# Field interactions with the layout transposed: plain float32 products of contraction 64

## The edit

The samples now lie along the free dimension, 512 to a tile, and the numbers of two fields lie on the 128 partitions, one field on each half. The host lays out the inputs so and puts the output back in order. Each step does two plain float32 matmuls of contraction 64, one with the weights and the sender on partitions 0 to 63, one on 64 to 127; each gives the 128 outputs of two pairs for 512 samples, in its own bank. VectorE multiplies both banks by one slab of two receiving fields (960 such operations in all); 64 steps of another kind ("inner") do this in two operations of 64 partitions x 512. There are 1,024 steps, 2,048 matmuls, four PSUM slots of two banks, and eight store buffers of 16 KB per partition. The stores (248, of 2 MB, each one stretch of HBM) are issued by SyncE, the loads by ScalarE. There are 8 loads of weights of about 1 MB and 64 loads of x of 512 KB. The splits, the transposes and their copies are gone, and all loops are unrolled. All lines of the kernel before are replaced; the diff shows the core of the lines added.

```diff
+FIELDS = 32
+DIM = 64
+P = 2 * DIM
+COLS = 512
+SLABS = FIELDS // 2
+QUADS = SLABS // 2
+
+def fields_of_slab(m):
+    return (2 * m, 2 * m + 1) if m % 2 == 0 else (2 * m + 1, 2 * m)
+
+def plan():
+    steps = []
+    for k in range(QUADS):
+        if k % 2:
+            steps.append(("inner", k))
+        steps += [("two", 4 * k, 4 * k + 2, m) for m in range(2 * k + 2, SLABS)]
+        steps.append(("two", 4 * k, 4 * k + 1, 2 * k + 1))
+        steps += [("two", 4 * k + 3, 4 * k + 1, m) for m in range(2 * k + 2, SLABS)]
+        if k % 2 == 0:
+            steps.append(("inner", k))
+    return steps
...
+STORE_BLOCKS = 8
+STORES = BLOCKS // STORE_BLOCKS
+LOAD_SLABS = 2
+LOADS = SLABS // LOAD_SLABS
...
+    PSUM_SLOTS = 4
+    STORE_SLOTS = 8
...
+        w_t = ctx.enter_context(nc.sbuf_tensor("w_t", [P, W_PAIRS * DIM], fp32))
+        x_t = ctx.enter_context(nc.sbuf_tensor("x_t", [P, SLABS, COLS], fp32))
+        store_ring = ctx.enter_context(nc.sbuf_tensor("store_ring", [P, STORE_SLOTS * STORE_BLOCKS * COLS], fp32))
+        products = ctx.enter_context(nc.psum_tensor("products", [P, PSUM_SLOTS, BANKS * COLS], fp32))
...
+        @block.sync
+            for t in range(TILES):
+                for s in range(STORES):
+                    slot = store_slot(t, s)
+                    last = max(o for o in range(N_STEPS) if first_block[o] < (s + 1) * STORE_BLOCKS)
+                    sp.wait_ge(step_done, t * N_STEPS + last + 1)
+                    at = slot * STORE_BLOCKS * COLS
+                    sp.dma_start(out_dram[t, s], store_ring[:, at:at + STORE_BLOCKS * COLS]) \
+                        .then_inc(stored[slot], 16)
...
+        @block.scalar
+            def load_w(c):
+                at = slice(c * W_LOAD_PAIRS * DIM, (c + 1) * W_LOAD_PAIRS * DIM)
+                act.dma_start(w_t[:, at], w_dram[c]).then_inc(w_loaded[c], 16)
+            def load_x(t, g):
+                if t:
+                    act.wait_ge(step_done, (t - 1) * N_STEPS + load_free[g] + 1)
+                act.dma_start(x_t[:, g * LOAD_SLABS:(g + 1) * LOAD_SLABS, :].rearrange("p m b -> p (m b)"),
+                              x_dram[t, g]).then_inc(x_loaded[g], 16)
...
+        @block.vector
+                    if q == 0 and stores_before(t, s):
+                        dve.wait_ge(stored[store_slot(t, s)], 16 * stores_before(t, s))
...
+                    dve.wait_ge(step_ready, t * N_STEPS + o + 1)
+                    at = (store_slot(t, s) * STORE_BLOCKS + q) * COLS
+                    if step[0] == "inner":
+                        for h, m in enumerate((2 * step[1] + 1, 2 * step[1])):
+                            last = nc.vector.tensor_tensor(
+                                store_ring[half(h), at:at + COLS], products[half(h), slot, h * COLS:(h + 1) * COLS],
+                                x_t[half(h), m, :], ALU.mult)
+                    else:
+                        last = nc.vector.tensor_tensor(
+                            store_ring[:, at:at + 2 * COLS].rearrange("p (q b) -> p q b", q=2),
+                            products[:, slot, :].rearrange("p (q b) -> p q b", q=2),
+                            x_t[:, step[3]:step[3] + 1, :].to_broadcast([P, 2, COLS]), ALU.mult)
+                    last.then_inc(step_done, 1)
...
+        @block.tensor
+                    if so_far >= PSUM_SLOTS:
+                        pe.wait_ge(step_done, so_far - PSUM_SLOTS + 1)
...
+                    for h, sender in enumerate((lower, upper)):
+                        at = W_WINDOWS[o][h] * DIM
+                        last = nc.tensor.matmul(products[:, slot, banks[h] * COLS:(banks[h] + 1) * COLS],
+                                                w_t[half(h), at:at + P], x_t[half(h), sender // 2, :],
+                                                start=True, stop=True)
+                    last.then_inc(step_ready, 1)
...
+    x_laid = x[:, fields, :].reshape(tiles, COLS, LOADS, LOAD_SLABS, P).transpose(0, 2, 4, 3, 1)
+    w_laid = _np.stack([w[side] for side in W_SIDES]).reshape(2, W_LOADS, W_LOAD_PAIRS, DIM, DIM) \
+        .transpose(1, 0, 4, 2, 3)
...
+    args.append(nc.dram_tensor("out_laid", (tiles, STORES, P, STORE_BLOCKS * COLS),
+                               _mybir.dt.from_np(_np.dtype("float32")), kind="ExternalOutput").ap())
+    laid = _np.asarray(r.results[0]["out_laid"]).reshape(tiles, STORES, 2, DIM, STORE_BLOCKS, COLS)
+    out = _np.empty((batch, PAIRS, DIM), laid.dtype)
+    out[:, PAIR_ORDER, :] = laid.transpose(0, 5, 1, 4, 2, 3).reshape(batch, PAIRS, DIM)
```

More of the change, by code:

```diff
@@ new lines, with block_pairs, pair_index @@
+STEPS = plan()
+def block_pairs(step):
+    if step[0] == "inner":
+        k = step[1]
+        return [((4 * k + 2, 4 * k + 3), (4 * k, 4 * k + 1))]
+    return [tuple((i, j) for j in fields_of_slab(step[3])) for i in step[1:3]]
+BLOCK_PAIRS = [pairs for step in STEPS for pairs in block_pairs(step)]
+BLOCKS = len(BLOCK_PAIRS)
+assert BLOCKS == PAIRS // 2
+def pair_index(i, j):
+    return i * (2 * FIELDS - i - 1) // 2 + j - i - 1
+PAIR_ORDER = [pair_index(i, j) for pairs in BLOCK_PAIRS for i, j in pairs]
@@ new lines, with weight_columns @@
+assert sorted(PAIR_ORDER) == list(range(PAIRS))
+def weight_columns():
+    sides, windows = ([], []), []
+    for step in STEPS:
+        if step[0] == "inner":
+            k = step[1]
+            windows.append((len(sides[0]) - 1, len(sides[1])))
+            sides[0].append(pair_index(4 * k, 4 * k + 1))
+            sides[1].append(pair_index(4 * k + 2, 4 * k + 3))
+        else:
+            windows.append((len(sides[0]), len(sides[1])))
+            for side, pairs in zip(sides, block_pairs(step)):
+                side.extend(pair_index(i, j) for i, j in pairs)
+    return sides, windows
@@ L26, in field_interaction_kernel @@
+W_SIDES, W_WINDOWS = weight_columns()
+W_PAIRS = len(W_SIDES[0])
+assert W_PAIRS == len(W_SIDES[1]) == PAIRS // 2
+W_LOADS = 8
+W_LOAD_PAIRS = W_PAIRS // W_LOADS
+STORE_BLOCKS = 8
+STORES = BLOCKS // STORE_BLOCKS
+LOAD_SLABS = 2
+LOADS = SLABS // LOAD_SLABS
 def field_interaction_kernel(nc: bass.Bass, x_dram: bass.AP, w_dram: bass.AP, out_dram: bass.AP):
     fp32 = mybir.dt.float32
-    fp32r = mybir.dt.float32r
     ALU = mybir.AluOpType
-    P = 128
-    BATCH, FIELDS, DIM = x_dram.shape
-    PAIRS = w_dram.shape[0]
@@ L34, in field_interaction_kernel @@
[L34 to L48, removed]
@@ L51, in field_interaction_kernel @@
[L51 to L74, removed]
@@ L75, in field_interaction_kernel @@
[L75 to L137, removed]
+    TILES = x_dram.shape[0]
+    N_STEPS = len(STEPS)
+    BANKS = 2
+    PSUM_SLOTS = 4
+    STORE_SLOTS = 8
+    first_block, n = [], 0
+    for step in STEPS:
+        first_block.append(n)
+        n += len(block_pairs(step))
@@ new lines, in slabs_read, with store_slot @@
+    def slabs_read(step):
+        if step[0] == "inner":
+            return {2 * step[1], 2 * step[1] + 1}
+        return {step[3], step[1] // 2, step[2] // 2}
+    load_free = [max(o for o, s in enumerate(STEPS) if any(m // LOAD_SLABS == g for m in slabs_read(s)))
+                 for g in range(LOADS)]
+    w_load_end = [max((max(w) + 2 - 1) // W_LOAD_PAIRS for w in W_WINDOWS[:o + 1]) for o in range(N_STEPS)]
+    w_load_end = [min(e, W_LOADS - 1) for e in w_load_end]
+    def store_slot(t, s):
+        return (t * STORES + s) % STORE_SLOTS
@@ L189, in w_t_half, with half @@
[L189 to L200, removed]
+        def half(h):
+            return slice(h * DIM, (h + 1) * DIM)
@@ L203, in _ @@
         @block.sync
         def _(sp):
[L205 to L225, removed]
@@ L226, in _ @@
-            load_w(0)
-            sp.dma_start(x_rows[:, 0, PIECE_FIELDS:FIELDS, :], x_dram[0:P, PIECE_FIELDS:FIELDS, :]) \
-                .then_inc(x_loaded[0], 16)
-            for b in range(1, W_SLOTS):
-                load_w(b)
-            load_x(1, 1)
-            for b in range(W_SLOTS, LOADS_AHEAD):
-                load_w(b)
-            for c in range(CHUNKS):
-                if c + LOADS_AHEAD < W_BLOCKS:
-                    load_w(c + LOADS_AHEAD)
-                if c % 2:
-                    store(0, c // 2)
@@ L240, in _ @@
-            load_x(2, 0)
-            with sp.Fori(0, TILES // 2 - 2) as k:
-                for s in (1, 0):
-                    for g in range(GROUPS):
-                        store(2 * k + 2 - s, g)
-                    load_x(2 * k + 4 - s, s)
-            for t in range(TILES - 3, TILES):
-                for g in range(GROUPS):
-                    store(t, g)
-                if t == TILES - 3:
-                    load_x(TILES - 1, 1)
-            for slot in range(STORE_SLOTS):
-                last_group = GROUPS - STORE_SLOTS + slot
-                sp.wait_ge(stored[slot], 16 * (stores_before(TILES - 1, last_group) + 1))
@@ L256, in _ @@
-        @block.gpsimd
-        def _(pool):
-            nc.gpsimd.memset(identity[:, :], 0.0).then_inc(identity_zeroed, 1)
```

(199 more changed lines are left out.)

73 lines of the change are left out of this document (31 added, 42 removed).

## The computation

```python
# r_x: (4096, 32, 64), W: (496, 64, 64)
xi = x[:, IDX_I, :]
xj = x[:, IDX_J, :]
out = jnp.einsum('bpd,ped->bpe', xi, W) * xj      # (4096, 496, 64), 520 MB
```

## Where the time went without the edit

| | before |
|---|---|
| median of 3 runs | 1441.99 us (1441.79 to 1443.14) |
| span of the profiled execution | 1441.0 us (its slowest core's; there is one) |
| TensorE matmul, busy | 1276.1 us, 89% |
| VectorE, busy | 1232.3 us, 86% |
| ScalarE, busy | 550.0 us, 38% |
| GpSimd, busy | 205.1 us, 14% |
| transfers, queue 1 | 561.81 MB, 98.1% of the 16 engines' span |
| HBM read, written | 41.68 MB, 520.09 MB |
| chain of waits that ended last | VectorE 36%, DMA 31%, TensorE 18%, issue 11% |

### Profiler output for the unedited kernel

How to read it: one execution, slowest core, us unless ns; L and a number is a source line. 1 busy time by engine, 2 the same in 40 slices (tenths; PEclk the granted TensorE clock), 3 DMA queues, 4 the chain that set the end, 5 groups by cost and what they waited for, 6 DMA issues and landing times.

```text
span 1441.0 us, 22668 instructions
## 1 busy us (share of the span) xinstructions
PE 1276.1 (89%) x7064; PEld 1075.1 (75%) x7064; DVE 1232.3 (86%) x1919; ACT 550.0 (38%) x990; POOL 205.1 (14%) x196
## 2 busy tenths in 40 slices
PE   7998988888988889988889888889888899888897
PEld 6777877777877777877778777778777777777785
DVE  5888988888988888988889888889888889888897
ACT  6643432333432334333334323333323343333341
POOL 6611110111110111111111101111101111111110
PEclk9999999999999999999999999999999999999998
DMA  8989999999999999999999999999999999999999
GB/s 281 343 331 416 394 410 397 392 389 395 387 408 397 391 393 390 399 401 388 400 392 389 410 392 389 401 393 389 415 389 386 400 385 401 410 389 391 395 408 373
DMA packets 82959, 561.99 MB, mean 390 GB/s; under 512 B 9216, under 2 KB 9216, under 8 KB 78976
## 3 DMA queue, kind: packets, MB, share of 16 engines
q1 hardware_dynamic: 82944, 561.81, 98.1%
HBM read 41.68 MB, written 520.09 MB: 390 GB/s over the span
## 4 chain that ended last, share of the span: by engine, by line
DVE 36%; DMA 31%; PE 18%; issue 11%; ACT 1%; POOL 1%; DVEq 1%; SPq 0%; ACTq 0%
DVE store_ring L389 36%; DMA out_dram<-store_ring 31%; PE products L465 15%; PE transposes L431 2%; PE products L419 1%; ACT x_t L325 1%; POOL store_ring L268 1%; DMA store_ring<-in_L_rec_W 0%; DVEq L384 0%; ACT store_ring L304 0%; SPq L220 0%; DVE w_t L375 0%; POOL x_split L274 0%; DVEq L383 0%; ACT w_t L310 0%
## 5 line engine op out<-in xcount | busy, mean ns | idle before, releaser
L389 DVE TENSOR_TENSOR store_ring<-products,x_rows 128x1024 f32<-128x1024 f32 (+14 forms) x1888 | 1214.0, 711 | 191.1 <-DMA out_dram<-store_ring 126.3
L465 PE MATMUL products<-w_t,x_t 128*128 128x512 f32 (+7 forms) x5824 | 1189.9, 357 | 127.5 <-DVE store_ring L389 126.6
L465 PEld LDWEIGHTS products<-w_t,x_t 128*128 128x128 f32 x5824 | 960.2, 198 | 315.5 <-DVE store_ring L389 217.0
L325 ACT CAST x_t<-transposes 64x512 fp32r<-64x512 f32 (+3 forms) x768 | 437.7, 570 | 850.6 <-PE transposes L431 844.6
L274 POOL TENSOR_TENSOR x_split<-x_rows,x_split 128x512 f32<-128x512 f32 (+1 forms) x128 | 160.7, 1256 | 1178.1 <-ACT x_split L313 1178.1
L431 PE MATMUL transposes<-identity,x_split 128*128 128x128 f32 x992 | 156.3, 279 | 23.4 <-DVE store_ring L389 16.3
L431 PEld LDWEIGHTS transposes<-identity,x_split 128*128 128x128 f32 x992 | 107.6, 141 | 26.6 <-issue 26.1
L313 ACT CAST x_split<-x_rows 128x512 fp32r<-128x512 f32 (+1 forms) x128 | 77.7, 607 | 5.9 <-DMA x_rows<-in_r_x 2.9
L268 POOL TENSOR_TENSOR store_ring<-store_ring 128x256 f32<-128x256 f32 x62 | 44.0, 736 | 21.6 <-ACT store_ring L304 21.6
L419 PE MATMUL products<-identity,store_ring 128*128 128x128 f32 x248 | 37.4, 288 | 4.5 <-POOL store_ring L268 2.2
L419 PEld LDWEIGHTS products<-identity,store_ring 128*128 128x128 f32 x248 | 28.5, 146 | 14.1 <-POOL store_ring L268 12.1
## 6 DMA issues: line engine op xcount, KB each, us to landing
out_dram<-store_ring SPq DMA_DIRECT2D x512, 992.0 KB, 7.3
x_rows<-in_r_x SPq DMA_DIRECT2D x31, 1024.0 KB, 10.6
store_ring<-in_L_rec_W SPq DMA_DIRECT2D x31, 256.0 KB, 5.8
x_rows<-in_r_x SPq DMA_DIRECT2D x1, 768.0 KB, 5.8
x_rows<-in_r_x SPq DMA_DIRECT2D x1, 256.0 KB, 4.2
```

The lines of the kernel that those rows point to most:

```text
L325: last = nc.scalar.copy(x_t[start:start + lanes, slot, way, 0:cols], transposes[source:source + lanes, n % FILL_BANKS, 0:cols])
L389: last = nc.vector.tensor_tensor(store_ring[:, at:at + count * DIM], products[:, slot, (pair - start) * DIM:(pair - start + count) * DIM], ...
L465: last = nc.tensor.matmul(products[:, slot, at:at + count * DIM], x_t[:, n % FILL_SLOTS, way, f * P:(f + 1) * P], w_t[:, pair * DIM:(pair ...
```

## Expected

The prediction took transfers as the bound: 562 MB at 415 to 420 GB/s takes 1,340 to 1,354 us, plus about 5 us for the first load and 7 for the last store; likeliest 1,350 us, range 1,300 to 1,445.

## Measured

The edit saved 7.4% of the run time.

The changed kernel took 1335.66 us (median of 4 runs, 1335.32 to 1335.91) against 1442.57 us before (4 runs, 1441.79 to 1444.57): a ratio of 0.926, 95% interval 0.9247 to 0.9273, or 107 us less. The profiled execution has a span of 1333.6 us.

The account below looks back on a forecast made before the run.

Parts of the forecast that it names:

- the bound: Whole kernel: transfers set the end before, and still after, with VectorE at about 1,300 us just below them.
- the form of the sum: Whole kernel: 562 MB at 415 to 420 GB/s takes 1,340 to 1,354 us, plus first load and last store.
- The rate: Transfers: expected to rise from 395 GB/s on average to 415 to 420 GB/s.
- The start: Start of the changed kernel: the first load adds about 5 us.
- The end: End of the changed kernel: the last store adds about 7 us.
- the step that failed: Transfers: more stores in flight should fill the slices near 340 GB/s, giving 415 to 420 GB/s.
- off the bounding path: ScalarE, GpSimd and TensorE: the splits, transposes and copies that leave were said not to bound the kernel; no size given.
- Its busy time: VectorE: 960 operations of 1,171 us and 128 of 88 us make 1,259 us, about 1,300 with gaps.
- the forecast durations: VectorE: one operation takes 1,220 ns at 1024 columns and 684 ns at 512 columns.
- The forecast of 0.855 us for a product: TensorE: a 512-column float32 product streamed four times takes 0.855 us, fitting under VectorE's 1.22 if the halves run side by side.
- The price of the opposite: TensorE: four streams per product without overlap, 1.71 us per step, 1,751 us, near 1,800 with weight loads; chance about 0.22.

## Afterwards

### Why the prediction was right, and where its steps failed

**The time.** Forecast were 1,350 us, in 1,300 to 1,445; 1335.66 us were measured. The direction, the bound (transfers before and after) and the form of the sum, 562 MB over a rate, held. The terms of that sum make 1,352 to 1,366 us, so the forecast stood just below them. It came within 14 us by two errors that partly cancel, which is luck in part. The rate was forecast as 415 to 420 GB/s and was 428, which makes 1,314 us of 562.43 MB, 26 to 40 us less. The start cost some 4 us of the 5 forecast (60 us at 402 GB/s). The end was forecast with 7 us for the last store and took some 15: from 1300 to 1334 us the changed kernel moved 7.75 MB, 18 us of work at 428 GB/s.

**Why the rate rose: the step that failed.** The prediction put the lows near 340 GB/s down to too few stores in flight, and expected 16 KB per partition, 2 MB stores and a deeper ring to fill them. It listed the loads' own queue among the changes and gave it no part in this. The lows came with the loads. In the kernel before, a load of 1 MB stood in one lump between the stores of each tile, and for some 8 us the rate was 363 and 279 GB/s where the stores before it had 417 to 423. VectorE then stalled for 4.5 us, TensorE's clock fell to half, and a second, smaller low followed (365 and 359 GB/s in one tile, where the transfer engines were 88% busy). The main cause of the gain, 43 to 48.5 of 107 us, is that this lump is gone. With only the load cut into four pieces of 256 KB between the stores, on the same queue, the kernel before took 1399.37 us; with only the whole load put on another queue, 1393.05 us. Both were measured in the kernel before. In the changed kernel, with all loads put back between the stores, two loads of 512 KB in a row took the rate to 340 and 357 GB/s, and one by itself left it at 418; the 25 us that this kernel lost (1360.55 us) go mainly with another cost: a load landed 28.9 us after its issue and not 11.1, and VectorE stood for up to 16.2 us at each new tile. The part that the prediction named is small: with stores of 1 MB in a ring of the same bytes the changed kernel took 1347.93 us (12 us for the size), and with only four of them in the ring 1356.64 us (9 us more for the depth). In the stretch of 100 to 1300 us these two kernels ran at 420 and 416 GB/s against 428. Why a lump of reads among writes runs slowly is open. That reads in bulk are not slow by themselves is shown: the changed kernel's first 60 us, half of them loads by bytes, ran at 402 GB/s with the empty start in it.

**The start.** The prediction had the splits, transposes and copies on ScalarE, GpSimd and TensorE off the bounding path. That fits the trace after 100 us and not before it. In the first 100 us of the kernel before, while the weights are split and transposed, the transfers stood at 310 GB/s with a share of 0.89 and 0.84; the changed kernel had 402 and 431. The 10.4 MB between them are worth 24 us, the second cause. This is read from the traces and was not isolated by a run.

**The sum.** Of the 107 us, 43 are the lump, 6 the queue and the packets of the load, 12 the size of the stores and 9 the depth of the ring, which leaves some 36 to the rest of the change. The first two were measured in the kernel before and the others in the changed one, so the shares hold for this order of the steps. Of the 36 about 23 are the start (18.8 and 12.8 MB were moved in its two stretches by the kernel before with loads on their own queue, 24.0 and 17.0 by the changed kernel with four slots of 1 MB). The last 13 are about what 416 GB/s for 412 is worth over the 1,200 us between, and what raised that is not told apart.

**VectorE.** Its busy time was forecast as 1,259 us, and 1,300 with gaps; it was 1190.8. The single operations had the forecast durations (1217 and 687 ns against 1220 and 684), but back-to-back ones overlap: four fit in 4.62 us. So the floor under the transfers is lower by some 70 us than was forecast.

**TensorE.** The forecast of 0.855 us for a product and of a step that fits under VectorE's 1.22 if the halves run side by side held: a step takes 0.86 us. The price of the opposite, 1,751 to 1,800 us, counted four streams of each product and no overlap at the full clock. With both products on one half the kernel took 3514.19 us. The missing term is the clock: there a load of weights took 333 ns throughout, as in the changed kernel before its clock rose from 1.2 to 2.4 GHz, and 187 ns after. At the same clock the overlap is worth a factor of two. The Trainium skill, "FP8 and Floating Point Precision", "TensorE Precision Notes", has true FP32 as four passes. The trace agrees: 512 columns at 0.417 ns in four streams make the 0.86 us of a step with the halves side by side, and at half the clock the 1.7 us of a product on one half. The Trainium skill, "TensorE: Matmul & The Clock Gate", Part 3, has small matmuls at different tile positions run at the same time in one array; the records here, in pairs, agree.

**What is left.** The Trainium skill, "DMA: Bandwidth & Descriptors", "Where 436 GB/s comes from", gives 435.2 GB/s as the ceiling of the ports; the 428 of the body are 98% of it. If that is the ceiling here too, only the start and the end have much left.

### What to carry to other kernels

When transfers bound a kernel, read their rate in slices as short as one store, beside the times of issue of the loads: an average of 98% busy hid stretches at two thirds of the rate, and the DMA share doesn't show them. Put loads between stores in small pieces, or on their own queue, before you rebuild layouts for bigger packets; that was 43 to 48.5 us of 107 here, bigger packets and more buffers 21. With large stores queued ahead, keep loads off the stores' queue, since each then waits for megabytes. And before you compare two kernels' matmuls, check that the same instruction takes the same time in both; if it does not, the clock is part of the difference.

### What the runs showed of the hardware that was not expected

- **A stalled TensorE loses its clock.** In the kernel before, TensorE was busy for 0.98 us of 400 to 404 us, and its granted clock was 0.50 (1.2 GHz) in the 4 us after. Over the span it was 0.942 before and 0.987 with the loads on their own queue. What the clock alone costs was not isolated by a run.
- **A TensorE that never stalls can stay at the low clock.** With both products of a step on one half of the partitions it was busy for 3495.6 of 3512.4 us, and by its durations (333 ns for each load of weights, against 187 at 2.4 GHz) it stayed at 1.2 GHz. With the halves in turn it began to work at 8.78 us and had the full clock by 13.00 us. Why the other did not is open.
- **The transfer engines don't end together.** Of the changed kernel, the last 34 us in slices of 0.85 us, and then the kernel with four 1 MB slots, its last 35 us:

```profile
GB/s 424 405 443 443 424 443 405 443 443 424 386 463 405 463 424 405 386 251 289 270 270 251 116 58 39 19 19 39 19 39 19 19 39 19 39 19 19 39 0 0
```

```profile
GB/s 431 421 440 393 393 421 412 440 403 412 421 421 449 403 412 412 431 449 384 431 412 421 440 403 421 412 431 440 384 431 412 431 449 403 421 393 178 47 0 0
```

With 16 MB queued, the rate falls to 19 to 39 GB/s for the last 12 us, which is one of the sixteen engines at the 27 GB/s that each has in the body: the packet records show a single engine busy from 1320 to 1333 us, one packet of 16 KB every 0.61 us, and 9 to 11 engines in the 5 us before. With 4 MB queued, the fall is over in 3 us. Depth and size bring 21 us over the span in spite of a tail that costs about 13 us more.
